# Retention steps: VectorE's square sums ahead of the older tile's head scaling, and GpSimd's wide root ahead of its row root

**Profiler page.** How to read it: one execution, slowest core, us unless ns; L and a number is a source line. 1 busy time by engine, 2 the same in 40 slices (tenths; PEclk the granted TensorE clock), 3 DMA queues, 4 the chain that set the end, 5 groups by cost and what they waited for, 6 DMA issues and landing times. The chain is left out here.

```text
span 1071.8 us, 30223 instructions
## 1 busy us (share of the span) xinstructions
PE 1030.9 (96%) x11810; PEld 904.5 (84%) x11810; DVE 692.3 (65%) x1843; ACT 626.7 (58%) x1230; POOL 396.0 (37%) x424
## 2 busy tenths in 40 slices
PE   6999999999999999999999999998898899999998
PEld 5788898988888898898988889897576778888886
DVE  5767666667666667766767576667567456555555
ACT  4677767776776777677677677667323332222222
POOL 5432515334261432515325152301335425444441
PEclk9999999999999999999999999999998799999999
DMA  7321303123030321303023030202200024333431
GB/s 209 101 63 34 94 2 94 29 72 80 17 99 2 94 68 33 94 3 98 24 72 84 17 93 17 55 2 74 64 2 2 1 49 126 103 103 115 123 105 59
DMA packets 37776, 69.00 MB, mean 64 GB/s; under 512 B 4864, under 2 KB 29184, under 8 KB 37648
## 3 DMA queue, kind: packets, MB, share of 16 engines
q1 hardware_dynamic: 37648, 67.23, 22.9%
HBM read 66.11 MB, written 1.11 MB: 63 GB/s over the span
## 5 line engine op out<-in xcount | busy, mean ns | idle before, releaser
L957 DVE CUSTOM_DVE_ANT_0 probs<-scores,mask 128x384 f32<-128x384 f32 (+1 forms) x384 | 200.1, 571 | 111.6 <-PE attn_out L589 58.0
L618 PE MATMUL turned<-ident_f,probs 128*128 128x128 f32 (+1 forms) x1632 | 229.7, 278 | 6.0 <-DVE probs_t L971 3.3
L826 ACT ACTIVATE probs<-probs,neg_max 128x1601 f32<-128x1601 f32 x128 | 208.2, 1627 | 0.1
L618 PEld LDWEIGHTS turned<-ident_f,probs 128*128 128x128 f32 (+1 forms) x1632 | 179.0, 140 | 19.1 <-DVE probs_t L971 7.3
L835 ACT ACTIVATE probs_t<-turned 128x512 f32<-128x512 f32 (+1 forms) x353 | 155.3, 474 | 16.2 <-PE turned L618 15.3
L1370 PE MATMUL turned<-x_high,wgu_parts 128*128 128x512 f32 x400 | 128.1, 402 | 0.9 <-POOL x_low L1679 0.6
L515 POOL TENSOR_TENSOR out_masked<-out_copied,group 128x512 f32<-128x512 f32 x32 | 33.3, 1041 | 234.5 <-ACT out_copied L842 234.5
L215 POOL TENSOR_TENSOR ctx_parts<-ctx_raw,ctx_parts 128x768 fp32r<-128x768 f32 x64 | 115.3, 1802 | 12.1 <-ACT ctx_parts L889 7.2
L971 DVE COPY probs_t<-turned 128x512 f32<-128x512 f32 x151 | 103.2, 688 | 13.6 <-PE turned L618 9.9
L1637 ACT ACTIVATE acts_high<-gated 128x512 fp32r<-128x512 f32 x50 | 31.6, 632 | 112.0 <-DVE gated L1526 103.2
L1370 PEld LDWEIGHTS turned<-x_high,wgu_parts 128*128 128x128 f32 x400 | 73.4, 193 | 14.9 <-POOL x_low L1679 0.7
(11 more groups left out here) (250 smaller groups left out, 1997.9 us busy)
## 6 DMA issues: line engine op xcount, KB each, us to landing
ctx_raw<-in_ctx_t SPq DMA_DIRECT2D x48, 384.0 KB, 3.7
mask<-in_mask SPq DMA_DIRECT2D x32, 400.2 KB, 6.3
ctx_raw<-in_ctx_t SPq DMA_DIRECT2D x16, 450.0 KB, 3.8
wgu<-in_w_gu SPq DMA_DIRECT2D x25, 256.0 KB, 3.9
combine_rows<-combine_rows SPq DMA_DIRECT2D x20, 256.0 KB, 3.8
wdn<-in_w_dn SPq DMA_DIRECT2D x25, 128.0 KB, 3.9
combine_rows<-combine_rows SPq DMA_DIRECT2D x4, 448.0 KB, 3.9
combine_rows<-combine_rows SPq DMA_DIRECT2D x4, 384.0 KB, 3.7
```

The source lines that it names most:

```text
L618: mm = pe.transpose(bank[0:rows, q * P:(q + 1) * P], sm[(u // 4) % 2][u % 4][:, lt * P:lt * P + rows], ident_f[:, :])
L826: act.activation(sm[m][j][:, :], sm[m][j][:, :], ACT.Exp, bias=nmin[:, m, j:j + 1], scale=-1.0, accum_out=sums[ii % 2][s][:, 4 * m + j:4 * ...
L957: dve.tensor_tensor_reduce(out=sm[m][j][:, CO[c]:CO[c] + CH[c]], in0=bank_4[j][:, 0:CH[c]], in1=mk[s][:, CO[c]:CO[c] + CH[c]], scale=-1.0, ...
```

**Starting point.**

- time before, median of 3 runs: 1075.96 us (1072.32 to 1075.99)
- the profiled execution: time, span: 1073.59 us, 1071.8 us
- the stage of the change in the span: about 772 to 862 us
- busy over the span: PE, DVE, ACT, POOL: 96%, 65%, 58%, 37%
- starts of `head_normed` for tiles 0 to 7: 789.3, 795.4, 804.9, 813.6, 821.5, 828.7, 836.0, 846.4 us
- one `normed` in the stage's second half (DVE, mean): 461 ns
- one `residual`, `bn_stats`, `bn_aggr` (DVE, mean): 417, 428, 182 ns
- one `row_root` (POOL: add, then power): 0.22 and 0.57 us
- one `squared` (ACT): 0.42 us

**Computes.**

```python
x = x + xattn(layernorm(x), ctx, mask, ...)      # 16 x 64 rows of 256, 16 heads
# retention, per tile of 128 rows
Y  = (Q @ K^T * decay) @ V                       # by head, d = 16
mu, var = Y.mean(-1), Y.var(-1)                  # 16 heads: 16 means, 16 variances a row
Yn = (Y - mu) / sqrt(var + 1e-5) * gn_weight + gn_bias
x  = x + (silu(X @ W_G) * Yn) @ W_O
# experts read layernorm(x): one mean and one variance a row
h = (x - mean(x)) / sqrt(var(x) + 1e-5)
x = x + ffn(h)                                   # routed and shared experts
```

**Change tried.** VectorE's `square_sums` moves from the step after the centring (lag 4, near the head of the list) into the same step (lag 3), behind `residual`. `head_normed` keeps its lag of 4 but moves from ahead of `head_sums` to behind `square_sums`. On GpSimd `head_roots` follows with a lag of 3 instead of 4, ahead of `row_root`, and `low_part` goes first. No instruction is added or removed.

```diff
@@ vector
-        steps((2, decay_rest), (4, square_sums), (11, early_product), (5, gated), (11, early_low), (1, decay_first), (6, normed),
-              (0, rotate), (0, front), (4, head_normed), (3, head_sums), (3, centred), (5, residual), (5, moments))
+        steps((2, decay_rest), (11, early_product), (5, gated), (11, early_low), (1, decay_first), (6, normed),
+              (0, rotate), (0, front), (3, head_sums), (3, centred), (5, residual), (3, square_sums), (4, head_normed),
+              (5, moments))
@@ gpsimd
-        steps((4, head_roots), (7, low_part), (5, row_root))
+        steps((7, low_part), (3, head_roots), (5, row_root))
```

**Estimate beforehand.** TensorE, nearly full while tiles enter, and a ring in later steps were taken to bound the stage. A 3 us cost against a 1.5 us gain gave about +1 to +1.5 us: 1077 us, likely 1072.5 to 1080.5.

**After the run.** The kernel needs nearly the same time, 0.41% more.

| | before | changed |
|---|---|---|
| median of 10 runs each | 1074.80 us | 1078.74 us |
| ratio of the times, 95% interval | | 1.0041 (1.0024 to 1.0058) |
| the profiled execution: span | 1071.8 us | 1078.5 us |

The changed kernel is slower by 0.41%, some 4.4 us (2.6 to 6.2); the medians lie 3.9 us apart. In the timeline, the rows that answer to the earlier trace rows: the output projection, its residual on VectorE, the next step's turning on TensorE, and the scaling that waited 2.80 us before.

The account below looks back on a forecast made before the run.

Parts of the forecast that it names:

- The mechanism: While tiles enter, TensorE's next step opens with turning scaled heads, so it must wait for the later scaling: 3 us.
- A second wait: In the same stage, the row root behind the wide root delays VectorE's rotation; cost may rise, though TensorE counted later still.
- The term of the cost: At TensorE's step openings: turning waits about 1.3 us where TensorE had no slack, in two or three steps, 3 us.
- The reason given, the residual: The scaling stands behind the residual (0.42 us), which waits for the output projection near the end of TensorE's step.
- The gain of 1.5 us: Later steps: a scaling finds its wide root done a step earlier, some 0.6 us less in each of two or three.
- The ring of these steps: Later steps: the loop through square sums, roots, normalisation, head sums, centring and square sets the pace, 7.24 us between scalings.
- the estimated 6.6: Later steps: the ring's length in the new order, its operations and handoffs added up, about 6.6 us.
- The clock: From 820 to 840 us, granted mean 0.63: needed for changes over 0.5%; faster that far 0.06, slower that far 0.09.

**Why the prediction was right in its range, and what it had wrong.**

The change made the kernel 0.41% slower (0.24 to 0.58%). The forecast was a time within 0.5%, leaning slower: 1077 us against 1075.96, a rise of 1 to 1.5 us. The mechanism was right and the size was not: the measured rise (4.4 us, 3.9 by the medians) is some three to four times the one forecast, and that the time still lay in the range (1072.5 to 1080.5 us) is owed to the width of the range.

1. **The cause.** VectorE now scales the heads of the older tile behind the residual and behind the newer tile's square sums. The residual waits for the output projection near the end of TensorE's step, and TensorE's next step opens with turning those heads. While tiles still enter, TensorE has next to no slack: busy for 19.09 of 20 us before, 17.87 changed, at full clock. It waited 1.13, 1.18, 0.96 and 0.96 us at the opening of steps 5 to 8, where before it did not wait. The stretch from step 4 to the values of step 8 grew from 32.63 to 36.14 us, by 3.51. With the scaling moved later still, behind the layer norm's moments, three of these waits grew by 0.52 us each and the stretch by 1.31. With the scaling alone behind the residual, and the square sums in their old place, the waits were 0, 0.85, 0.63 and 0.63 us and the stretch grew by 1.18: the wait of step 5 and a third of a microsecond of each other come with the square sums.

2. **A second wait stood behind the first.** GpSimd's row root now starts only when the wide root of 2.9 us ends, and VectorE's row normalisation, with the rotation behind it, comes late. The prediction named this and counted that TensorE would be later still, which was so. With the scaling alone put back, it came to light: TensorE waited 0.77 and 0.54 us for the rotated tile, and the ratio to the kernel before was still 1.0035. With the row root alone put back it was 1.0031. With both put back, steps 4 to 7 took 22.14 us, exactly as before the change (25.42 with it, 23.12 and 25.25 with one part undone). With the scaling early and the rotation ahead of the normalisation they took 22.15 us, and the whole kernel 1.0006 of the time before. The two costs lie side by side, so undoing one uncovers the other.

3. **The term of the cost was too small.** It was put at 1.3 us in two or three steps where TensorE had no slack, 3 us in all. For one step that was near: the turning started 1.21, 1.33, 1.13 and 1.12 us later behind the instruction ahead of it in steps 5 to 8. But these are four steps and 4.8 us. The reason given, the residual, holds from step 6 on; step 5 turns heads that were scaled in step 4, where they now wait for the newer tile's square sums. And TensorE had some slack: 0.47 and 0.67 us of waits for ScalarE's copy of the keys and 0.23 us for VectorE's decayed scores, which were there before, are gone from these steps. That leaves 3.4 of the measured 3.51 us.

4. **The gain of 1.5 us did not come.** It was to come from the later steps, 0.6 us in each of two or three. From the values of step 8 to the last turning it took 39.46 us before and after. The ring of these steps did get shorter, from 7.24 us to 6.84 between the turnings of steps 9 and 10, but not to the estimated 6.6; the row normalisation in it took 0.73 us, where it took 0.41 with GpSimd idle. And the way into that stretch got longer. From the values of step 8 to the next turning it was 5.32 us instead of 4.55, the turning having waited 1.58 us for late heads instead of 0.58. The scaling alone moved behind the residual, GpSimd's order and the square sums untouched, shows the same trade at better terms: 1.18 us lost while tiles enter, 1.15 us won later, ratio 1.0009.

5. **The clock is not the cause of the difference, though it adds noise to it.** In the profiled execution of the changed kernel TensorE fell to the lower of its two levels in step 3 (granted clock 0.61 from 780 to 784 us, 1.00 before), and the values' projection there took 2.01 us instead of 1.13. Up to that step both kernels have the same instructions in the same order. Of the six kernels with parts of the change two fell there as well (2.03 and 2.07 us) and four ran the projection at full clock (1.13 us). Executions with a mean granted clock of 0.989 to 0.990 took 1070.2 to 1073.9 us before and 1075.1 to 1077.4 changed. The Trainium skill, in "TensorE: Matmul & The Clock Gate", section "What's actually happening", says that idleness puts the clock at half and activity releases it, and that the same kernel can run a differing number of matmuls at the lower level from run to run. The second agrees with these profiles, which lost some 1.7 us in step 3, in step 7 or in neither. For the first, these rows show no idleness that goes with the fall: ahead of the values of step 3 TensorE waited 0.55 us in both executions, and only the changed kernel's fell behind it.

What stays open: the stretch accounts for 3.5 us, the runs say 2.6 to 6.2. The 2.29 us that the profiled execution lost ahead of step 4 and the 0.90 us behind the stage are not counted to the change, since up to the end of the first both kernels have the same instructions in the same order, and no kernel with parts of the change shows the second (213.8 to 214.3 us from the last turning to the end, 214.4 before, 215.3 changed). In both kernels without the two waits TensorE fell to the lower clock in step 7 (gate projection 3.00 and 3.41 us instead of 1.89); whether their order brings that about was not settled.

**What to carry to other kernels.**

Where engines run in order and one has no slack, ask of each moved instruction which wait it now stands behind, and who reads its result first: here 0.4 us of work moved behind a wait for TensorE, and TensorE read it at once. Two late results can hide behind each other, so that undoing either alone seems to clear it; try both undone before a cause is dropped. Count the gain of a shorter ring only in steps where the ring, and not its entry, sets the pace. Find the first instruction whose place in its engine's order changed: what two profiles differ in ahead of it (here 2.29 us) is not the change.

**What the hardware showed that was not expected.**

Two of VectorE's operations took longer while GpSimd subtracted two 128x256 tensors. Two rows of the changed kernel, the row normalisation and what GpSimd did then:

```profile
832.92 0.72 POOL L1680 TENSOR_TENSOR x_low<-ret_k_t,x_high 128x256 fp32r<-128x256 f32 x1
...
833.06 0.73 DVE L1499 TENSOR_SCALAR rotated<-o_all,ln_mean_var,ln_rstd 128x256 f32<-128x256 f32 x1 [2.21 <-POOL ln_rstd L1676]
```

The same normalisation took 0.41 us at 807.57 us, with GpSimd idle. The head scaling took 0.94 us before at 828.72 us, just behind the start of such a subtraction on GpSimd (828.65 us, 0.72 us long), and 0.41 to 0.42 us in all eight tiles after. Not every operation of GpSimd does this. Beside the wide root, which reads two tensors as well, VectorE's addition of two 128x512 tensors took 0.69 us, the same as at 788.70 us with GpSimd idle; these rows are of the kernel before:

```profile
792.49 2.90 POOL L1667 TENSOR_TENSOR gn_stats<-gn_stats,power 128x16 f32<-128x16 f32 x1
...
794.56 0.69 DVE L1444 TENSOR_TENSOR rotated<-rotated,rot_sin 128x512 f32<-128x512 f32 x1
```

The Trainium skill's page "SBUF — State Buffer", section "SBUF: two separate sides", has VectorE and GpSimd share a pair of ports that, for some of VectorE's operations, one of them holds for a whole instruction. The rows of the subtraction agree with that: VectorE's instruction ended behind GpSimd's both times, by 0.15 and 0.29 us. They show it as a longer instruction, not as a wait ahead of it. The rows of the wide root show no such hold.
